# Queries and keys of an eight-head attention by Strassen's scheme

### What is the reference?

```python
# x: 16 x 64 x 1024, that is 1024 tokens of width 1024
x = x + xattn(layernorm(x), ctx, ctx, ...)
x = x + attn(layernorm(x), Wq, Wk, Wv, Wo, ...)
x = x + ffn(layernorm(x), W1, b1, W2, b2)

# attn: T = 64 tokens in each of 16 sequences, H = 8 heads, two parts of D = 64 in each
q = (x @ Wq).reshape(Bz, Tl, H, 2, D)
k = (x @ Wk).reshape(Bz, Tl, H, 2, D)
v = (x @ Wv).reshape(Bz, Tl, H, 2 * D)
o1 = attend(q[..., 0, :], k[..., 0, :])      # causal softmax, then times v
o2 = attend(q[..., 1, :], k[..., 1, :])
o = o1 - lam * o2
o = o * rsqrt(mean(o * o, axis=-1) + EPS) * g * (1.0 - LAMBDA_INIT)
return o.reshape(Bz, Tl, E) @ Wo

# ffn: both weights are ternarized before use
delta = 0.05 * max(abs(W)); mask = abs(W) > delta
alpha = sum(where(mask, abs(W), 0)) / max(sum(mask), 1)
Wt = alpha * sign(W) * mask
```

### What does the change do?

- A head's queries and keys are taken as one 2 x 2 block product. The left blocks are the transposed tokens (chunks 0 to 3 and 4 to 7, first and second half of the tokens), the right blocks are the head's weights (query and key, chunks 0 to 3 and 4 to 7). It is made of seven products of four chunks each, in place of eight.
- VectorE makes four sums of left blocks once (`left_sums`), four sums of right blocks per head (`right_sums`, `right_sum_4`), and per head four additions that collect products into `qT` and `kT` (`collect_qk`). ScalarE copies three banks per head in place of four.
- The left sums lie where the residual `xo` lay. So ScalarE issues the writes of the residual to memory, one for each tile, and it is loaded again after the last head.
- The weights of queries and keys have two buffers and come in one transfer per head. Wo comes in three parts.
- For every other tile of W1, ScalarE makes the sum of magnitudes: Abs, then Relu with the bias -threshold and an accumulator. The threshold times the count is added back in `totals`. VectorE's third pass over such a tile is gone.
- Near the end, the residual comes back in eight transfers in place of two.

```diff
-        wqk_sb = sb("wqk_sb", [P, 2, NC, P], 192 * KB)
+        wqk_sb = [sb("wqk_a", [P, 2, NC, P], 192 * KB), sb("wqk_b", [P, 2, NC, P], 136 * KB)]
+        tw = sb("tw", [P, 4, NC // 2, P], 144 * KB)
+        xs = sb("xs", [P, 4, NC // 2, BANK], 0)
...
             for h in range(H):
-                t1_turn(WH * h)
-                if h < H - 1:
-                    sp.wait_ge(q_done, 2 * h + 2)
-                    sp.dma_start(wqk_sb[:, 0], wqk[h + 1, :, 0]).then_inc(wq_in, 16)
-                for i in range(1, WH):
+                if 1 <= h < H - 1:
+                    load_qk(h + 1)
+                if h == H - 1:
+                    load_wo(1, 4, 6)
+                for i in range(WH):
                     t1_turn(WH * h + i)
-                if h < H - 1:
-                    sp.wait_ge(k_done, 2 * h + 2)
-                    sp.dma_start(wqk_sb[:, 1], wqk[h + 1, :, 1]).then_inc(wk_in, 16)
-
+                sp.wait_ge(m_done, 7 * h + 7)
...
+                act.wait_ge(xs_ready, t + 1)
+                act.dma_start(x_dram[:, t, :], xo[:, t, :]).then_inc(x2_put, 16)
...
             def count(n):
                 act.wait_ge(t_ready, n + 1)
-                A(w_buf[n % 2][:, :], t_out[:, n % 2, :], ACT.Square, accum_out=wacc[:, 1, n:n + 1]).then_inc(t_counted, 1)
+                w = w_buf[n % 2][:, :]
+                if n % 2 == 0:
+                    A(w, w, ACT.Abs).then_inc(abs_ready, 1)
+                    act.wait_ge(abs_ready, n + 1)
+                    A(w, w, ACT.Relu, bias=thr[:, 1, 0:1], accum_out=wacc[:, 0, n:n + 1]).then_inc(abs_ready, 1)
+                    act.wait_ge(abs_ready, n + 2)
+                A(w, t_out[:, n % 2, :], ACT.Square, accum_out=wacc[:, 1, n:n + 1]).then_inc(t_counted, 1)
...
             for h in range(H):
                 if h:
                     exps(h)
+                part(h, 0, qT[:, 0:BANK], 0)
+                part(h, 1, kT[:, BANK:2 * BANK], 1)
                 count(WH * h)
-                for j in range(2):
-                    act.wait_ge(q_done, 2 * h + j + 1)
-                    A(qT[:, j * BANK:j * BANK + BANK], bank(j), ACT.Copy).then_inc(q_out, 1)
                 if h:
                     put_aT(h)
+                    squares(h)
                 count(WH * h + 1)
-                if h:
-                    squares(h)
-                act.wait_ge(k_done, 2 * h + 1)
-                A(kT[:, 0:BANK], bank(2), ACT.Copy).then_inc(k_out, 1)
                 count(WH * h + 2)
-                act.wait_ge(k_done, 2 * h + 2)
-                A(kT[:, BANK:2 * BANK], bank(3), ACT.Copy).then_inc(k_out, 1)
+                part(h, 6, qT[:, BANK:2 * BANK], 0)
                 if h:
                     put_oT(h)
                 count(WH * h + 3)
...
+            def factors(h, m, c):
+                w, half = wqk_sb[(h + 1) % 2], slice(BANK * (m == 6), BANK * (m == 6) + BANK)
+                right = (w[:, 0, c, :], tw[:, 0, c, :], tw[:, 1, c, :], w[:, 0, 4 + c, :], tw[:, 2, c, :],
+                         w[:, 1, 4 + c, :], tw[:, 3, c, :])[m]
+                left = (x2T[:, c, half], xs[:, 0, c, :], xs[:, 1, c, :], x2T[:, 4 + c, half], xs[:, 2, c, :],
+                        xs[:, 3, c, :], x2T[:, 4 + c, half])[m]
+                return right, left
+
+            def qk_product(h, m):
+                b = (0, 1, 0, 2, 0, 3, 0)[m]
+                if m == 0:
+                    pe.wait_ge(wqk_in[(h + 1) % 2], 16 * (h // 2) + 16)
+                    if h:
+                        pe.wait_ge(act_part, 3 * h)
+                if h == 0 and m in (0, 1, 3, 5):
+                    pe.wait_ge(v_out, 2 * NT - 3 + b)
+                if h == 0 and m in (1, 2, 4, 5):
+                    pe.wait_ge(xs_sum, 4 * (1, 2, 4, 5).index(m) + 4)
+                if m == 1:
+                    pe.wait_ge(tw_ready, 4 * h + 3)
+                if m == 2:
+                    pe.wait_ge(act_part, 3 * h + 1)
+                if m == 3 and h:
+                    pe.wait_ge(dve_part, 4 * h - 2)
+                if m == 4:
+                    pe.wait_ge(dve_part, 4 * h + 1)
+                if m == 5 and h:
+                    pe.wait_ge(dve_part, 4 * h)
+                if m == 6:
+                    pe.wait_ge(dve_part, 4 * h + 3)
+                    pe.wait_ge(tw_ready, 4 * h + 4)
+                fresh = m in (0, 1, 3, 5)
+                for c in range(4):
+                    right, left = factors(h, m, c)
+                    ins = mm(bank(b), right, left, start=(fresh and c == 0), stop=(c == 3), skip_group_check=not fresh)
+                ins.then_inc(m_done, 1)
...
             def scores(h):
-                pe.wait_ge(q_out, 2 * h + 2)
-                pe.wait_ge(k_out, 2 * h + 2)
+                pe.wait_ge(dve_part, 4 * h + 4)
                 for t in range(NT):
+                    if t == 4:
+                        pe.wait_ge(act_part, 3 * h + 3)
...
             for h in range(H):
-                pe.wait_ge(wq_in, 16 * h + 16)
-                for hf in range(2):
-                    if h == 0:
-                        pe.wait_ge(v_out, 2 * NT - 3 + hf)
-                    else:
-                        pe.wait_ge(q_out, 2 * h - 1 + hf)
-                    proj_T(0, 0, hf, q_done)
+                for m in range(3):
+                    qk_product(h, m)
                 if h:
                     turn(h)
-                pe.wait_ge(wk_in, 16 * h + 16)
-                for hf in range(2):
-                    if h == 0:
-                        pe.wait_ge(v_out, 2 * NT - 1 + hf)
-                    else:
-                        pe.wait_ge(k_out, 2 * h - 1 + hf)
-                    proj_T(1, 2, hf, k_done, range(NC // 2))
-                    if hf == 0 and h:
-                        weigh(h)
-                    proj_T(1, 2, hf, k_done, range(NC // 2, NC))
+                qk_product(h, 3)
+                if h:
+                    weigh(h)
+                for m in range(4, 7):
+                    qk_product(h, m)
                 if h:
                     put_oT(h)
                     pe.wait_ge(on_ready, h)
...
+            def left_sums():
+                V.wait_ge(x2_put, 16 * NT)
+                V.wait_ge(x2_out, 2 * NT)
+                lo, hi = slice(0, BANK), slice(BANK, 2 * BANK)
+                for c in range(4):
+                    V.tensor_tensor(xs[:, 0, c, :], x2T[:, c, hi], x2T[:, 4 + c, hi], ALU.add).then_inc(xs_sum, 1)
+                for c in range(4):
+                    V.wait_ge(xs_sum, c + 1)
+                    V.tensor_tensor(xs[:, 1, c, :], xs[:, 0, c, :], x2T[:, c, lo], ALU.subtract).then_inc(xs_sum, 1)
+                for c in range(4):
+                    V.tensor_tensor(xs[:, 2, c, :], x2T[:, c, lo], x2T[:, c, hi], ALU.subtract).then_inc(xs_sum, 1)
+                for c in range(4):
+                    V.wait_ge(xs_sum, 4 + c + 1)
+                    V.tensor_tensor(xs[:, 3, c, :], x2T[:, 4 + c, lo], xs[:, 1, c, :], ALU.subtract).then_inc(xs_sum, 1)
+
+            def right_sums(h):
+                w = wqk_sb[(h + 1) % 2]
+                V.wait_ge(wqk_in[(h + 1) % 2], 16 * (h // 2) + 16)
+                if h:
+                    V.wait_ge(m_done, 7 * h - 2)
+                V.tensor_tensor(tw[:, 2], w[:, 1, 4:8, :], w[:, 1, 0:4, :], ALU.subtract).then_inc(tw_ready, 1)
+                V.wait_ge(tw_ready, 4 * h + 1)
+                V.tensor_tensor(tw[:, 1], tw[:, 2], w[:, 0, 0:4, :], ALU.add).then_inc(tw_ready, 1)
+                V.tensor_tensor(tw[:, 0], w[:, 1, 0:4, :], w[:, 0, 0:4, :], ALU.subtract).then_inc(tw_ready, 1)
+
+            def right_sum_4(h):
+                if h:
+                    V.wait_ge(m_done, 7 * h)
+                V.wait_ge(tw_ready, 4 * h + 2)
+                V.tensor_tensor(tw[:, 3], wqk_sb[(h + 1) % 2][:, 0, 4:8, :], tw[:, 1], ALU.subtract).then_inc(tw_ready, 1)
+
             V.wait_ge(scanned, SCANS_V)
+            right_sums(0)
+            left_sums()
+            right_sum_4(0)
             own.done(V.memset(a_bd[:, :, :], 0.0))
...
                 own.done(V.tensor_scalar(t, w[:, :], thr[:, 1, 0:1], None, ALU.is_lt))
+                if n % 2 == 0:
+                    V.scalar_tensor_tensor(t, w[:, :], thr[:, 0, 0:1], t, ALU.is_gt, ALU.subtract).then_inc(t_ready, 1)
+                    return
...
+            def collect_qk(h, i):
+                q0, k0, k1 = qT[:, 0:BANK], kT[:, 0:BANK], kT[:, BANK:2 * BANK]
+                to, b, more = ((k0, 0, k1), (q0, 2, q0), (k1, 0, k1), (k0, 3, k0))[i]
+                V.wait_ge(m_done, 7 * h + 3 + i)
+                V.wait_ge(act_part, 3 * h + 2)
+                if i >= 2:
+                    V.wait_ge(dve_part, 4 * h + 1)
+                V.tensor_tensor(to, bank(b), more, ALU.add).then_inc(dve_part, 1)
+
             for h in range(H):
                 if h:
                     shift(h)
+                    right_sum_4(h)
                 ternary(WH * h)
                 if h:
                     combine(h)
```

(89 more changed lines are left out.)

### What did one profiled run look like?

The page is one execution under the profiler, slowest core; times in us unless marked ns, Lnnn a source line. Parts: engine busy times, 40 slices in busy tenths (PEclk is TensorE's granted clock), DMA queues, the critical chain, the costliest instruction groups (busy, mean ns, idle before and its releaser), DMA issues.

```text
span 1440.1 us, 16974 instructions
## 1 busy us (share of the span) xinstructions
PE 1380.3 (96%) x6706; PEld 658.7 (46%) x6706; DVE 809.5 (56%) x1392; ACT 442.8 (31%) x702; POOL 2.4 (0%) x10
## 2 busy tenths in 40 slices
PE   6969999999999799999999999999999999999993
PEld 4534445445344344444555555444444444444441
DVE  3223424324233388847677776755677862576865
ACT  1111202112112122113444433101666665433333
POOL 0000000000000000000000000000000000000000
PEclk9989999999999999999999999999999999999998
DMA  9999999999989676654344433234587871222253
GB/s 389 421 421 417 420 421 412 414 385 409 397 324 402 249 251 224 240 215 132 125 125 139 134 123 125 73 104 153 166 243 236 236 221 44 70 77 77 77 193 122
DMA packets 109246, 338.61 MB, mean 235 GB/s; under 512 B 40432, under 2 KB 55152, under 8 KB 84848
## 3 DMA queue, kind: packets, MB, share of 16 engines
q1 hardware_dynamic: 107152, 330.19, 62.6%
q10 hardware_dynamic: 2016, 7.34, 1.3%
HBM read 300.27 MB, written 37.22 MB: 234 GB/s over the span
## 4 chain that ended last, share of the span: by engine, by line
PE 79%; issue 14%; DMA 4%; DVE 2%; ACT 0%; SPq 0%; DVEq 0%; POOLq 0%; POOL 0%
PE ps L879 15%; PE ps L1003 15%; PE ps L809 11%; PE ps L865 8%; PE ps L955 8%; PE ps L719 7%; PE ps L761 4%; DMA ctx_sb<-in_ctx 4%; PE ps L740 4%; PE ps L791 2%; PE ps L901 1%; PE ps L743 1%; PE ps L919 1%; PE ps L856 1%; PE ps L702 0%
## 5 line engine op out<-in xcount | busy, mean ns | idle before, releaser
L879 PE MATMUL ps<-x2T,wqk_sb 128*128 128x512 f32 x512 | 224.1, 594 | 0.0
L1018 PE MATMUL ps<-t_half,hl 128*128 128x512 f16 x896 | 193.7, 379 | 2.3 <-DMA t_half<-t_dram 2.3
L809 PE MATMUL ps<-ctx_sb,attnT 128*64 128x512 f32 (+1 forms) x832 | 180.6, 593 | 3.3 <-DMA ctx_sb<-in_ctx 3.3
L529 ACT ACTIVATE stg<-ps 128x512 f32<-128x512 f32 (+1 forms) x80 | 44.3, 554 | 356.7 <-PE ps L740 313.3
L879 PEld LDWEIGHTS ps<-x2T,wqk_sb 128*128 128x128 f32 x512 | 95.6, 190 | 112.9 <-issue 112.4
L1018 PEld LDWEIGHTS ps<-t_half,hl 128*128 128x128 f16 x896 | 87.6, 98 | 108.3 <-issue 2.8
L1003 PE MATMUL ps<-x3h,t_buf 128*128 128x512 f16 x512 | 121.0, 379 | 0.0
L1003 PE MATMUL ps<-x3l,t_buf 128*128 128x512 f16 x512 | 121.0, 379 | 0.0
L719 PE MATMUL ps<-ctxT,x1T 128*64 128x512 f32 x512 | 116.1, 599 | 1.4 <-DMA ctxT<-in_ctxT 1.4
L1382 DVE TENSOR_TENSOR hl<-hq,hl 128x512 f16<-128x512 f32 x112 | 76.4, 690 | 66.5 <-ACT hl L651 66.4
L809 PEld LDWEIGHTS ps<-ctx_sb,attnT 128*64 128x64 f32 (+1 forms) x832 | 59.2, 137 | 118.9 <-issue 111.7
(11 more groups left out here) (172 smaller groups left out, 1386.1 us busy)
## 6 DMA issues: line engine op xcount, KB each, us to landing
ctxT<-in_ctxT SPq DMA_DIRECT2D x64, 1024.0 KB, 15.2
ctx_sb<-in_ctx SPq DMA_DIRECT2D x16, 4096.0 KB, 21.3
ctx_sb<-in_ctx SPq DMA_DIRECT2D x16, 2048.0 KB, 11.5
w_scan<-in_w1t SPq DMA_DIRECT2D x32, 512.0 KB, 4.9
w_buf<-in_w1t SPq DMA_DIRECT2D x32, 512.0 KB, 3.7
w_scan<-in_w2t SPq DMA_DIRECT2D x32, 512.0 KB, 4.7
w_buf<-in_w2t SPq DMA_DIRECT2D x32, 512.0 KB, 4.0
t_dram<-t_set SPq DMA_DIRECT2D x16, 1024.0 KB, 6.4
```

Source lines behind the costliest of these rows:

```text
L809: ins = mm(bank(ea + hf)[C * b:C * b + C, :], attnT[0:w, slots[mt], C * b:C * b + C], ctx_sb[0:w, mt, b, hf * BANK:hf * BANK + BANK], star ...
L879: ins = mm(bank(b0 + hf), wqk_sb[:, w, c, :], x2T[:, c, hf * BANK:hf * BANK + BANK], start=(c == 0), stop=(c == NC - 1))
L1018: ins = mm(bank(b), hl[:, r % RING, n, s * P:s * P + P], t_half[:, r % BRING, :], start=(fresh and k == 0 and n == 0), stop=(k == HK - 1 a ...
```

### What were the times without the change?

| what | before |
|---|---|
| median of three runs | 1442.07 us |
| the profiled execution's own time | 1441.94 us |
| span of its profile | 1440.1 us |
| TensorE busy | 1380.3 us (96%) |
| VectorE busy | 809.5 us (56%) |
| ScalarE busy | 442.8 us (31%) |
| mean granted clock of TensorE | 0.987 |
| products for queries and keys, from first to last | 626.4 to 879.4 us, 512 passes, 224.1 us busy |
| last scan of weights on VectorE ends | 618.7 us |

### What was expected?

It took TensorE's chain to bound the head loop before, and VectorE's waits and order to put the period at 30.0 us after: 1442 - 16 - 3 + 1 - 1 = 1423 us, range 1414 to 1432 us.

### Did it help?

Change in run time: -1.6%.

| | before | after |
|---|---|---|
| device time, median | 1443.38 us (4 runs, 1440.46 to 1444.97) | 1420.20 us (4 runs, 1418.37 to 1421.07) |
| ratio after to before | | 0.984, 95% interval 0.982 to 0.9861 |
| the profiled execution's own time | 1441.94 us | 1420.17 us |
| span of its profile | 1440.1 us | 1418.1 us |
| first query or key product to the first product of the output projection | 626.37 to 881.91: 255.5 us | 626.58 to 859.88: 233.3 us |

A forecast was written before the change was run, and what follows sets the result against it.

The forecast's parts named there:

- Passes on the path: Loop over the heads: eight of 64 TensorE passes go, 3.5 us per head, 28 us in all, if VectorE keeps up.
- VectorE as the runner-up: Loop over the heads: VectorE busy 27.2 us in a period of 28.8, hardly any slack, so its order matters.
- the step that set the period: Steady head: VectorE waits to collect products, ends its last tile about 30 us after its start; period 30.0 us.
- the other path: After the scores: VectorE's combination ends some 11.1 us later, while TensorE wants to turn at 10.5 us.
- The sixteen sums of left blocks: First head: VectorE makes these sums first, 16 at 0.69 us, 11 us.
- the eight new additions: Each head on VectorE: eight additions of 512 columns at 0.69 us each, 5.5 us.
- The first two heads: Start of the head loop: first head gains 3 us, having no turn; 1 us goes again in the second.
- A late tile of W1: First head: a tile of W1 is reloaded later, counted within that head's gain of 3 us.
- The residual near the end: Near the kernel's end: splitting the residual's return gives perhaps 1 us.
- Slower by a loop of waits: Head loop: VectorE's waits, three ScalarE passes and reload exceed 32.3 us, say 33; 1448 us; slower by over 0.3%: 0.04.

### Why was the prediction right, and where its sizes were off?

**The main cause.** The kernel became faster, by 23 us, because TensorE, which set the time of the loop over the heads and waited in it only once, 0.8 us in the first head, makes seven products per head for queries and keys in place of eight. Each takes 3.44 us, so 27.5 us leave the path. 22.2 us of them were gained in the loop, and 5.3 us went to TensorE's new waits for VectorE, of which 4.0 us are recorded as waits. With one product per head made twice, and all else of the change kept, the kernel took 1441.46 us, 0.9999 of before, and a head's period, from one round of scores to the next, was 32.29 us again. The part that gives ScalarE every other sum of magnitudes was worth nothing in the kernel before, alone: 1442.55 us, 0.9996 of before.

**Passes on the path.** The prediction said that 3.5 us per head go, 28 us in all, and that all of it counts if VectorE keeps up. Right: with the waits at the turn (TensorE's transposition of the weights of attention, which VectorE has just combined) taken away by a reordering of one sum, the period was 28.86 us, 3.43 us under before.

**VectorE as the runner-up.** It said that VectorE would be busy about 27.2 us in each head, with hardly any slack, and that its order would matter, because the combination ends after TensorE wants to turn. Right in kind: VectorE was busy 26.7 of 29.4 us, and all seven turns waited. With the fourth sum of right blocks moved from the front of the head to behind the combination the waits nearly went, and 1416.72 us were measured. With 2.45 us of sums per head put back on VectorE, the kernel took 1430.65 us, and only the pass ahead of the turn cost time (1.3 us per head).

**What was off: the step that set the period.** The prediction put the period at 30.0 us; it was 29.4. It let VectorE's whole chain set it, which was to end its last tile 30 us after its start. In the trace that chain ended after 29.2 us (801.19 to 830.38 us), 0.2 us before the scores that VectorE then waits for, so it held nobody up. With one sum moved, VectorE did the same work within a period of 28.86 us and still waited 0.2 us for the scores. What set the period is the other path that the prediction named and then passed over: the combination, which it saw end 11.1 us after the scores (its own terms add up to 10.8 us), while TensorE wants to turn at 10.5 us. It ended 10.7 us after them (801.17 to 811.90 us). By that path the prediction's own numbers give 28.8 + 0.6 = 29.4 us. That this is the measured number to a tenth is in part luck. The prediction had a wait of 0.6 us there, and 0.33 us were measured. The other 0.2 us of the period is mostly an overlap of TensorE's passes (0.16 us) that the wait ends, and this the prediction did not have.

**A size that was off.** The prediction added the durations of the rows, but short additions that follow each other start before the last one's record ends. The sixteen sums of left blocks have records of 0.68 us each and took 9.7 us from first to last, 0.61 us each, where 11 us were forecast. In a steady head the eight new additions took 5.0 us from start to start, where 5.5 us were forecast, and so VectorE was busy 26.7 and not 27.2 us.

**The first two heads.** A gain of 3 us in the first and a loss of 1 us in the second, against the steady period, were forecast. The first gave 2.6 us (29.50 us before, 26.93 us after). A late tile of W1, which was forecast, held VectorE there, and TensorE waited 1.2 us for it. The second took 29.90 us (653.51 to 683.41 us), 0.5 us more than the later ones, because VectorE's shift began 0.6 us after the scores. Together that is 2.1 us gained, where 2 us were forecast.

**The residual near the end.** The split of its return was given 1 us. It brought nothing: from the end of the loop to the end of the span there are 558.2 us in both traces.

**The sum.** The prediction forecast a gain of 19 us, and the loop gave 22.2 us. Seven periods of 29.41 in place of 30.0 us are 4.1 us more, the first two heads 0.1 us more, and the residual 1 us less.

**Slower by a loop of waits.** The rival, a loop of VectorE, ScalarE and the reload of a tile that exceeds 32.3 us, did not come about. It shows once, in the first head, where VectorE waited 3.0 us for a tile that is reloaded only after ScalarE's three passes over its buffer. With the magnitude sums back on VectorE, and so one pass there in place of three, it waited 1.0 us:

```profile
644.33 0.75 DVE L1322 TENSOR_SCALAR t_out<-w_buf,thr 128x1024 f16<-128x1024 f32 x1 [1.04 <-DMA w_buf<-in_w1t]
```

**What became of the 27.5 us**, in the traces: 22.2 us were gained in the loop. The missing 5.3 us are, to within 0.1 us, six periods of 29.41 in place of 28.86 us (3.3 us), one of 29.90 us (1.0 us) and the first head (26.93 us, where 29.50 us less one product would be 26.06: 0.9 us). The kernel with the moved sum still waits 0.9 us in the first head; what would take that away was not tried.

### What carries over to other kernels?

Where one engine hardly ever waits in a loop, work taken from it is gained in full only while the next busiest engine delivers in time. What counts is not that engine's sum of busy time but each place where the first one waits for it. So after such a change read the new waits of the engine that sets the time: here one sum of 0.7 us, not needed until three products later, stood ahead of the turn and cost 0.55 us per head. Moving work to an idle engine was worth nothing here while the engine it left had slack, and 10 us once another change had taken that slack away; test such parts together and not only one by one.

### What did the runs show of the hardware?

Back-to-back additions on VectorE overlap in their records: of 128 x 512 fp32 elements each takes 0.68 us by its own record, and the next starts 0.60 us after it (four begin at 624.40 us, the next four at 626.81 us). The chain view counts it rightly, as 2.41 us for four.

```profile
624.48 2.41 DVE xs L1282 x4
626.89 2.41 DVE xs L1285 x4
```

So a forecast for a full engine is better made from start to start than from durations.

ScalarE's Abs and Relu passes over 128 x 1024 elements took 1.05 and 1.15 us, and no load of a function table came with them: the whole trace has 32 table loads of 1.28 us after the change, as many as before it, and in the loop they belong to the exponential and the square root alone. The Trainium skill, in "ScalarE: Activation LUTs", section "Table sets: the hidden batching unit", says that cheap functions such as relu and abs come with every set; by that rule nothing is to be loaded for them, and the trace agrees.

The scans ahead of the loop were slower beside the added transfers. The residual goes to memory while W1 and W2 are scanned: from 560 to 600 us the DMA engines were busy 0.87 of the time, before the change 0.72. The median landing of a scanned tile of W1 rose from 4.9 to 5.8 us, and that of the sixteen tiles of W2 scanned ahead of the loop from 5.1 to 6.5 us; the last of these scans ended 3.7 us later than before. In the first head VectorE so began its sums later, which may be a part of the 1.2 us that TensorE waited there. That these writes are the reason for the later scans was not tried by itself.
